# Two-layer graph network: the first layer's per-type sums stream past embedding matrices held as weights

## The chip, the cores and the metric

The kernel runs on one core of one Trainium2 chip. The time is the device time of one execution in microseconds (us); of several runs the median is given. The engines are PE (TensorE, matrix products; PEld is its weight load), DVE (VectorE), ACT (ScalarE), POOL (GpSimd) and SP (SyncE, which issues most DMA transfers).

## What is computed

12500 nodes with 16 features, 400000 edges sorted by target node, eight edge types. The first layer multiplies each edge's source row with its type's 16x16 matrix, sums the messages by target and feeds a gated unit; a normalisation follows, then a second layer over the same edges. The change touches the first layer's messages only:

```python
A = edge_emb[edge_type].reshape(-1, MSG_DIM, HID_DIM)
h_src = features[edge_src]
msg = jnp.einsum('emh,eh->em', A, h_src)
m = jax.ops.segment_sum(msg, edge_dst, num_segments=n_nodes)
gi = m @ w_ih.T + b_ih
gh = features @ w_hh.T + b_hh
...
h_new = (1.0 - z) * n + z * features
```

## The kernel before

The 400000 edges are cut into 128 lists of 3125 consecutive edges; each list has its own window of 128 target nodes. In a first stretch DVE sorts each list by source node, ACT counts the sorted edges in blocks of 128 source nodes (98 buckets), and the results go to DRAM. Then comes the first layer (functions `window_pe`, `window_act`, `window_dve`, `window_pool`, `window_sync`, one per engine), a stretch that computes the gates and the normalisation, and the second layer.

The first layer has two pieces of work, and each engine's program runs them in one written order. Engines wait for each other by semaphores that count steps (`hold` is a wait plus a count).

*Expansion* of bucket n (98 of them) gives every edge its source row. SP loads a row of places broadcast to all partitions into `A_RB` (L831; two buffers, so it waits until the degree passes over the bucket two before are done). DVE turns it into a 0/1 matrix by comparing it with the partition number (`transposed`, L998). PE multiplies it with the bucket's node rows in eight groups of eight products into two PSUM banks (`source_rows`, L918), ACT copies each group to `A_ZS` (L873), POOL scatters that to `zx` in DRAM (L799). ACT also adds the 0/1 matrix up along the free axis into the degrees (`degrees`, L879: two passes over 4096 elements). `slot_places` (L926, L865) prepares the places of a later bucket.

*Step* `it` (100 of them) takes 32 tiles of 128 edges, one tile of each of 32 lists: SP loads them from `zx` into `A_X` (L838). DVE makes the matrix of target places `A_W` (`places`, L1004) and the rows masked by type `A_XM` (`by_type`, L1017: three parts, because a f32 value is kept as three bf16 parts). PE multiplies `A_XM` with `A_W` in 32 x 3 products (`type_sums`, L940): for each list, 128 rows of (type, feature) by 128 target places. They go in eight chunks of 512 columns through two PSUM banks, and ACT copies each chunk to `A_GS` (L893). `place_counts` (L948) counts edges per place. One step later `messages` (L956) multiplies with the embeddings:

```python
def messages(it, y):
    hold(pe, f["g_sb"], EG * (it + 1) + 2)
    hold(pe, f["added"], it + 2)
    for k in range(KT):
        last = nc.tensor.matmul(banks[6][:, D * k:D * (k + 1)], aGS[:, y, P * k:P * (k + 1)], embC[:, :], start=True, stop=True)
    last.then_inc(f["y_ps"], 1)
```

Here the sums of a list are the stationary operand (128 columns to load) and the 128x16 matrix `embC` moves past them; the result, target places by features, lies in bank 6. DVE adds it to the window sums `A_win` (`add_sums`, L1025 for the counts and L1026).

A PE step is `source_rows(it + 10)`, `slot_places`, `messages(it - 1)`, `type_sums(it)`, `place_counts(it)`. An ACT step is the copies of the source rows, the place copy, the two degree passes, then the eight copies of the sums. A DVE step is `transposed(it + 11)`, `run_places`, `places(it)`, `by_type(it)`, `add_sums(it - 1)`. The first ten buckets are expanded before step 0. Steps 0 to 87 also expand a bucket, steps 88 to 99 do not. The steps stand in four pieces: a loop of 21 turns of four steps (L767), four steps written out, a loop of two turns of four steps without expansion (L772), and four steps written out. After the last step SP and ACT store the 128 windows from `A_win`.

Of the kernel before, what the change touches and what calls it, by code (L numbers as in the profile page):

```python
# [4 lines left out]
f32 = mybir.dt.float32  # L5
# [6 lines left out]
P = 128  # L12
# [80 lines left out]
def edge_network(nc, x, src, dst, etype, edge_emb, w_ih, w_hh, b_ih, b_hh, W1, b1, W2, b2, out):  # L93
# [3 lines left out]
    def sb(name, shape, dt):  # L97
        return ctx.enter_context(nc.sbuf_tensor(name, shape, dt))
# [23 lines left out]
    with ctx:  # L122
# [15 lines left out]
        embC = sb("embC", [P, D], f32)  # L138
# [60 lines left out]
        with ExitStack() as ph:  # L199
# [11 lines left out]
            aWin = sbX("A_win", [P, LISTS, D + 1], f32)  # L211
            aRB = sbX("A_RB", [P, 2, CAP * LISTS], bf16)
            ajunk = sbX("A_junk", [P, HC * LISTS], bf16)
            adeg = sbX("A_deg", [P, 2, BUCKETS], f32)
            aXB = sbX("A_XB", [P, 2, 3 * D], bf16)
            aZS = sbX("A_ZS", [P, 2, CAP * 3 * D], bf16)
# [49 lines left out]
        with ExitStack() as pg, nc.Block() as block:  # L266
# [58 lines left out]
            def _(act):  # L325
                n = 0
                act.wait_ge(s_wzero, 1)
                with nc.allow_non_contiguous_dma(reason="small transposed weights"):
                    for d, s in (
                        (embT[:, :], edge_emb.rearrange("t (m h) -> h (t m)", h=D)),  # L330
                        *((embC[D * i:D * (i + 1), :], edge_emb[i].rearrange("(m h) -> h m", h=D)) for i in range(TYPES)),
# [43 lines left out]
            def _(dve):  # L375
                nc.vector.memset(wg[:, :], 0.0)
                nc.vector.memset(W2bd[:, :], 0.0).then_inc(s_wzero, 1)
# [179 lines left out]
        with ExitStack() as ph:  # L557
# [3 lines left out]
            with ExitStack() as pg:  # L561
# [33 lines left out]
                "degc", "tile0", "tile1", "w", "xm", "g_ps", "g_sb", "d_ps", "y_ps", "added", "win", "wst")}  # L595
# [10 lines left out]
            with nc.Block() as block:  # L606
# [175 lines left out]
                def window_pool(pool):  # L782
# [8 lines left out]
                    def spread_rows(t, k):  # L791

                        n, u = QUADS * t + k, k % 2
                        nc.gpsimd.tensor_copy(aixc[:, u:u + 1], runI[:, bass.ds(n, 1)])
                        pool.drain()
                        hold(pool, f["e_sb"], EG * (n + 1) + 2)
                        if not isinstance(n, int) or n > 0:
                            hold(pool, f["scat"], 16 * n)
                        nc.gpsimd.indirect_dma_start(out=zx, out_offset=bass.IndirectOffsetOnAxis(ap=aixc[:, u:u + 1], axis=0), in_=aZS[:, u, :], in_offset=None).then_inc(f["scat"], 16)  # L799
# [59 lines left out]
                def window_act(act):  # L859
# [7 lines left out]
                    def source_rows(n, u):  # L867

                        for e in range(EG):
                            act.wait_ge(f["e_ps"], EG * (n + 1) + e + 1)  # L870
                            if e == 0 and (not isinstance(n, int) or n > 1):
                                hold(act, f["scat"], 16 * (n - 1))
                            nc.scalar.copy(aZS[:, u, ES * 3 * D * e:ES * 3 * D * (e + 1)], banks[e % 2][:, 0:ES * 3 * D]).then_inc(f["e_sb"], 1)  # L873

                    def degrees(n, u):

                        act.wait_ge(f["oht"], n + 1)
                        for h in range(2):
                            last = nc.scalar.activation(ajunk[:, :], aRB[:, u, HC * LISTS * h:HC * LISTS * (h + 1)], ACT.Identity, accum_out=adeg[:, h, bass.ds(n, 1)])  # L879
                            act.drain()  # L880
# [29 lines left out]
                def window_pe(pe):  # L910
# [40 lines left out]
                    def messages(it, y):  # L951
# [3 lines left out]
                        for k in range(KT):  # L955
                            last = nc.tensor.matmul(banks[6][:, D * k:D * (k + 1)], aGS[:, y, P * k:P * (k + 1)], embC[:, :], start=True, stop=True)  # L956
# [26 lines left out]
                    messages(ITERS - 1, 1)  # L983

                def window_dve(dve):
# [34 lines left out]
                    def add_sums(it, q):  # L1020
# [3 lines left out]
                        win = aWin[:, KT * q:KT * (q + 1), :]  # L1024
                        nc.vector.tensor_tensor(win[:, :, D:D + 1].rearrange("p k o -> p (k o)"), banks[5][:, 0:KT], win[:, :, D:D + 1].rearrange("p k o -> p (k o)"), ALU.add)  # L1025
                        nc.vector.tensor_tensor(win[:, :, 0:D], banks[6][:, :].rearrange("p (k m) -> p k m", m=D), win[:, :, 0:D], ALU.add)  # L1026
# [22 lines left out]
                    nc.vector.memset(aWin[:, :, :], 0.0)  # L1049
# [20 lines left out]
                    nc.vector.tensor_tensor(deg[:, :], adeg[:, 0, :], adeg[:, 1, :], ALU.add)  # L1070
# [985 lines left out]
```

## Time and profile before

| | us |
|---|---|
| median of three runs | 7127.31 (7125.02 to 7127.68) |
| the profiled execution | 7130.07 |
| its span from first to last instruction | 7128.3 |
| PE busy in the span | 4746.0 (67%) |
| weight loads busy | 4068.5 (57%) |
| DVE busy | 4532.8 (64%) |
| ACT busy | 3321.5 (47%) |
| product with the embeddings (L956), busy on PE | 1364.0 |

The busy shares are means over stretches with different bounds: the sort (to about 356 us) runs without PE, the first layer lies between about 535 and 3440 us, the second from about 3600 us on. What counts for this change is read from the first layer's stretch. A row of a timeline gives start, length, engine, line, operation, output and inputs, and in brackets the idle time before it and what ended that. The granted clock of PE is given as a share of 2.4 GHz; 0.50 is the lower level of 1.2 GHz.

### The profile page before, as it was taken

The numbers are of one execution on the slowest core, as the hardware profiler recorded it, in microseconds if no ns is written. First come the engines' busy times: TensorE is split into PE (matmuls) and PEld (weight loads), VectorE is DVE, ScalarE is ACT, GpSimd is POOL, SyncE is SP. The second block draws the span as 40 slices with busy tenths as digits, with TensorE's granted clock in tenths as the row PEclk, the third lists the DMA queues.
The fourth block names the chain that finished last, engine by engine and source line by source line (L and its number), as shares of the span: only waits on it lengthen the run. The fifth ranks groups of instructions, "written<-read, shape, count | busy, mean of one in ns | idle before, by whom it ended". The sixth has DMA issues, their size and how long they took to land. (4 is left out here: it accounts for less than half of the span.)

```text
span 7128.3 us, 189755 instructions
## 1 busy us (share of the span) xinstructions
PE 4746.0 (67%) x75203; PEld 4068.5 (57%) x75203; DVE 4532.8 (64%) x4592; ACT 3321.5 (47%) x4896; POOL 624.2 (9%) x794
## 2 busy tenths in 40 slices
PE   0002989898898988999435776666666667676630
PEld 0002888888888888899334554555455555454420
DVE  9902444444444444445133888999999999999961
ACT  5986555555555555542012444444444444444400
POOL 0002100000000000000000001111111111110010
PEclk9995666666666666666556777888887887787755
DMA  9305434443443443431127676777776777775422
GB/s 264 122 3 196 132 115 119 121 123 116 120 127 115 128 120 115 120 89 18 22 93 230 179 205 185 195 197 202 196 204 188 204 192 206 193 202 131 102 67 49
DMA packets 1517661, 1016.90 MB, mean 143 GB/s; under 512 B 1408792, under 2 KB 1409018, under 8 KB 1453031
## 3 DMA queue, kind: packets, MB, share of 16 engines
q1 hardware_dynamic: 1435320, 719.18, 39.0%
q0 software_dynamic: 45472, 260.14, 9.9%
q10 hardware_dynamic: 36102, 25.57, 1.4%
q8 instruction: 700, 11.47, 0.7%
q14 instruction: 67, 0.55, 0.0%
HBM read 715.71 MB, written 288.97 MB: 141 GB/s over the span
## 5 line engine op out<-in xcount | busy, mean ns | idle before, releaser
L956 PE MATMUL bank<-embC,A_GS 128*128 128x16 f32 x6464 | 1364.0, 369 | 18.1 <-issue 14.9
L956 PEld LDWEIGHTS bank<-embC,A_GS 128*128 128x128 f32 x6464 | 1356.0, 326 | 31.1 <-issue 30.8
L893 ACT COPY A_GS<-bank 128x512 f32<-128x512 f32 x800 | 468.7, 586 | 1057.3 <-PE bank L940 1035.5
L1025 DVE TENSOR_TENSOR A_win<-bank,A_win 128x32 f32<-128x32 f32 x101 | 21.5, 213 | 1348.9 <-PE bank L956 1348.5
L940 PE MATMUL bank<-A_W,A_XM 128*128 128x128 bf16 x9600 | 790.1, 254 | 13.5 <-DVEq L1018 2.0
L940 PEld LDWEIGHTS bank<-A_W,A_XM 128*128 128x128 bf16 x9600 | 759.3, 117 | 47.5 <-issue 41.1
L879 ACT ACTIVATE A_junk<-A_RB 128x4096 bf16<-128x4096 bf16 x196 | 708.7, 3616 | 13.2
L1017 DVE TENSOR_TENSOR A_XM<-A_X,A_MK 128x4096 bf16<-128x4096 bf16 x300 | 669.6, 2287 | 12.1 <-issue 7.7
L1740 PE MATMUL bank<-B_XB,B_RB 128*128 128x32 bf16 x18816 | 519.9, 179 | 163.0 <-issue 66.9
L1673 ACT ACTIVATE B_H<-bank,b1c 128x512 f32<-128x512 f32 x800 | 484.0, 688 | 267.7 <-PE bank L1770 267.7
L1740 PEld LDWEIGHTS bank<-B_XB,B_RB 128*128 128x128 bf16 x18816 | 500.7, 98 | 182.0 <-issue 177.8
L1717 PEld LDWEIGHTS bank<-B_Zp,B_W 128*128 128x128 bf16 x9696 | 265.0, 103 | 530.4 <-issue 529.5
L1717 PE MATMUL bank<-B_Zp,B_W 128*128 128x16 bf16 x9696 | 272.9, 173 | 436.4 <-DVE B_WinB L1835 434.3
L918 PE MATMUL bank<-A_XB,A_RB 128*128 128x48 bf16 x6272 | 303.5, 197 | 300.0 <-ACT A_ZS L873 130.5
L1678 ACT ACTIVATE B_V<-bank,b2c 128x512 f32<-128x512 f32 x200 | 137.5, 687 | 781.6 <-PE bank L1779 781.6
L1915 DVE TENSOR_TENSOR B_OH<-iota,B_relT 128x4096 bf16<-128x4096 bf16 x196 | 448.7, 2289 | 48.9 <-issue 28.1
L873 ACT CAST A_ZS<-bank 128x384 bf16<-128x384 f32 x784 | 341.7, 479 | 245.8 <-PE bank L918 240.3
L918 PEld LDWEIGHTS bank<-A_XB,A_RB 128*128 128x128 bf16 x6272 | 251.3, 105 | 346.9 <-issue 328.2
L1645 ACT COPY B_ZS<-bank 128x512 f32<-128x512 f32 x392 | 228.5, 586 | 415.8 <-PE bank L1740 314.3
L1779 PE MATMUL bank<-B_H,W2bd 128*32 128x512 f32 x1600 | 306.2, 847 | 151.3 <-ACT B_S L1638 100.9
L1751 PE MATMUL bank<-B_XPD,B_WT 128*128 128x32 bf16 x9600 | 268.7, 181 | 122.6 <-issue 110.2
L371 PE MATMUL bank<-identF,bad 128*1 128x128 f32 x1 | 0.4, 374 | 525.4 <-DVEq L503 525.4
(241 smaller groups left out, 7117.7 us busy)
## 6 DMA issues: line engine op xcount, KB each, us to landing
A_RB<-relt SPq DMA_DIRECT2D x98, 2048.0 KB, 7.4
B_RB<-relt SPq DMA_DIRECT2D x174, 1024.0 KB
B_WT<-reld SPq DMA_DIRECT2D x100, 1024.0 KB, 10.0
B_GB<-zs SPq DMA_DIRECT2D x100, 512.0 KB, 12.6
zd<-zeros SPq DMA_DIRECT2D x100, 384.0 KB
A_X<-zx SPq DMA_DIRECT2D x100, 384.0 KB, 8.9
zd<-B_Zp SPq DMA_DIRECT2D x100, 384.0 KB, 8.2
B_RB<-relt ACTq DMA_DIRECT2D x22, 1024.0 KB
```

The costliest lines, as they stand in the source:

```text
L873: nc.scalar.copy(aZS[:, u, ES * 3 * D * e:ES * 3 * D * (e + 1)], banks[e % 2][:, 0:ES * 3 * D]).then_inc(f["e_sb"], 1)
L879: last = nc.scalar.activation(ajunk[:, :], aRB[:, u, HC * LISTS * h:HC * LISTS * (h + 1)], ACT.Identity, accum_out=adeg[:, h, bass.ds(n, 1)])
L893: nc.scalar.copy(aGS[:, y, 512 * c:512 * (c + 1)], banks[2 + c % 2][:, :]).then_inc(f["g_sb"], 1)
L918: last = nc.tensor.matmul(banks[e % 2][:, 3 * D * j:3 * D * (j + 1)], aRB[:, u, P * (ES * e + j):P * (ES * e + j + 1)], aXB[:, u, :], star ...
L940: last = nc.tensor.matmul(banks[2 + c % 2][:, P * j:P * (j + 1)], aXM[:, y, i, k, :, :].rearrange("p t h -> p (t h)"), place_of(y, k), sta ...
L956: last = nc.tensor.matmul(banks[6][:, D * k:D * (k + 1)], aGS[:, y, P * k:P * (k + 1)], embC[:, :], start=True, stop=True)
L1017: nc.vector.tensor_tensor(aXM[:, y, i, :, :, :].rearrange("p k t (h i) -> p k t h i", i=2), part, mask, ALU.mult)
L1673: last = nc.scalar.activation(wHs[:, c, :], banks[c][:, :], ACT.Relu, bias=b1c[:, :])
L1717: last = nc.tensor.matmul(banks[7][:, D * k:D * (k + 1)], wW[:, y, k // 2, :, k % 2], wZp[:, y, 1, k, i, :], start=(i == 0), stop=(i == 2))
L1740: last = nc.tensor.matmul(banks[e % 2][:, 2 * D * j:2 * D * (j + 1)], wRB[:, e // 2, P * (CAP // QUADS * (e % 2) + j):P * (CAP // QUADS * ...
L1779: last = nc.tensor.matmul(banks[4][2 * D * c:2 * D * (c + 1), :], W2bd[:, :], wHs[:, c, :], start=True, stop=True)
L1915: nc.vector.tensor_tensor(wOH[:, v, :, :, :], iota2[:, :, :].unsqueeze(1).to_broadcast([P, CAP // 4, P, 2]), wrelT[:, u, CAP // 2 * v:CAP ...
```

## The change

The operands of `messages` change roles. `embC`, widened with zeros to 32 columns, is the stationary operand, and the sums in `A_GS` move past it, four lists (512 columns) a product. Each product fills 32 partitions of the output, so four of them stand in the four column groups of a bank; eight products fill banks 4 and 6. The messages come out turned, features by target places, and are summed so in `A_WT`; the counts have an array of their own, `A_cnt`. After the last step PE turns the sums by 32 transposes and DVE copies them into `A_win`, which now lies in the memory of `A_GS`. To make room, the scaled source rows `A_ZS` have one buffer instead of two (ACT waits for the scatter of the bucket before), and the degree passes are four over 2048 elements instead of two over 4096.

```diff
-        embC = sb("embC", [P, D], f32)
+        embC = sb("embC", [P, 2 * D], f32)
...
-            aWin = sbX("A_win", [P, LISTS, D + 1], f32)
+            aWin = aGS[:, 0, 0:LISTS * (D + 1)].rearrange("p (l w) -> p l w", w=D + 1)
+            aWT = sbX("A_WT", [P, QUADS, 2, 512], f32)
+            aCnt = sbX("A_cnt", [P, LISTS], f32)
...
-            ajunk = sbX("A_junk", [P, HC * LISTS], bf16)
-            adeg = sbX("A_deg", [P, 2, BUCKETS], f32)
+            ajunk = sbX("A_junk", [P, HC * LISTS // 2], bf16)
+            adeg = sbX("A_deg", [P, 4, BUCKETS], f32)
...
-            aZS = sbX("A_ZS", [P, 2, CAP * 3 * D], bf16)
+            aZS = sbX("A_ZS", [P, CAP * 3 * D], bf16)
...
+                nc.vector.memset(embC[:, :], 0.0)
...
-                            if e == 0 and (not isinstance(n, int) or n > 1):
-                                hold(act, f["scat"], 16 * (n - 1))
-                            nc.scalar.copy(aZS[:, u, ES * 3 * D * e:ES * 3 * D * (e + 1)], banks[e % 2][:, 0:ES * 3 * D]).then_inc(f["e_sb"], 1)
+                            if e == 0 and (not isinstance(n, int) or n > 0):
+                                hold(act, f["scat"], 16 * n)
+                            nc.scalar.copy(aZS[:, ES * 3 * D * e:ES * 3 * D * (e + 1)], banks[e % 2][:, 0:ES * 3 * D]).then_inc(f["e_sb"], 1)
...
-                        for h in range(2):
-                            last = nc.scalar.activation(ajunk[:, :], aRB[:, u, HC * LISTS * h:HC * LISTS * (h + 1)], ACT.Identity, accum_out=adeg[:, h, bass.ds(n, 1)])
+                        for h in range(4):
+                            last = nc.scalar.activation(ajunk[:, :], aRB[:, u, HC * LISTS // 2 * h:HC * LISTS // 2 * (h + 1)], ACT.Identity, accum_out=adeg[:, h, bass.ds(n, 1)])
...
-                        for k in range(KT):
-                            last = nc.tensor.matmul(banks[6][:, D * k:D * (k + 1)], aGS[:, y, P * k:P * (k + 1)], embC[:, :], start=True, stop=True)
+                        for c in range(EG):
+                            last = nc.tensor.matmul(banks[4 + c // 4 * 2][2 * D * (c % 4):2 * D * (c % 4 + 1), :], embC[:, :], aGS[:, y, 512 * c:512 * (c + 1)], start=True, stop=True)
...
+                    hold(pe, f["added"], ITERS + 2)
+                    for q in range(QUADS):
+                        for h in range(2):
+                            for j in range(QUADS):
+                                last = nc.tensor.transpose(banks[2 * q + h][:, P * j:P * (j + 1)], aWT[:, q, h, P * j:P * (j + 1)], identF[:, :])
+                            last.then_inc(f["t_ps"], 1)
...
-                        win = aWin[:, KT * q:KT * (q + 1), :]
-                        nc.vector.tensor_tensor(win[:, :, D:D + 1].rearrange("p k o -> p (k o)"), banks[5][:, 0:KT], win[:, :, D:D + 1].rearrange("p k o -> p (k o)"), ALU.add)
-                        nc.vector.tensor_tensor(win[:, :, 0:D], banks[6][:, :].rearrange("p (k m) -> p k m", m=D), win[:, :, 0:D], ALU.add)
+                        nc.vector.tensor_tensor(aCnt[:, KT * q:KT * (q + 1)], banks[5][:, 0:KT], aCnt[:, KT * q:KT * (q + 1)], ALU.add)
+                        for h in range(2):
+                            nc.vector.tensor_tensor(aWT[:, q, h, :], banks[4 + 2 * h][:, :], aWT[:, q, h, :], ALU.add)
...
-                    nc.vector.memset(aWin[:, :, :], 0.0)
+                    nc.vector.memset(aWT[:, :, :, :], 0.0)
+                    nc.vector.memset(aCnt[:, :], 0.0)
...
-                    nc.vector.tensor_tensor(deg[:, :], adeg[:, 0, :], adeg[:, 1, :], ALU.add)
+                    nc.vector.tensor_reduce(deg[:, :], adeg[:, :, :].rearrange("p h n -> p n h"), AX.X, ALU.add)
+                    nc.vector.tensor_copy(aWin[:, :, D:D + 1].rearrange("p l o -> p (l o)"), aCnt[:, :])
+                    for q in range(QUADS):
+                        for h in range(2):
+                            hold(dve, f["t_ps"], 2 * q + h + 1)
+                            lists = aWin[:, KT * q + KT // 2 * h:KT * q + KT // 2 * (h + 1), 0:D].rearrange("p (c j) m -> p j c m", c=QUADS)
+                            nc.vector.tensor_copy(lists, banks[2 * q + h][:, :].rearrange("p (j c w) -> p j c w", j=QUADS, c=QUADS)[:, :, :, 0:D])
```

PE's program in the middle of a step of the expanding loop, before, from the place product to the first sums by type (the output stands left of the arrow, the moving and the stationary operand right of it in no fixed order, then the shape; the L243 rows are the counting of waits):

```order
L243 REGISTER_ALU x2
L926 MATMUL bank<-identB,A_relE 64x128
L243 ISA
L243 REGISTER_ALU
L956 MATMUL bank<-embC,A_GS 128x16 x32
L243 REGISTER_ALU x3
L940 MATMUL bank<-A_W,A_XM 128x128 x24
```

The same place in the changed program, where lines stand three later:

```order
L245 REGISTER_ALU x2
L929 MATMUL bank<-identB,A_relE 64x128
L245 ISA
L245 REGISTER_ALU
L959 MATMUL bank<-A_GS,embC 32x512 x8
L245 REGISTER_ALU x3
L943 MATMUL bank<-A_W,A_XM 128x128 x24
```

Nothing changes its place there; 32 products of 16 columns have become 8 of 512. On DVE the end of a step and the start of the next, before:

```order
L1017 TENSOR_TENSOR A_XM<-A_X,A_MK 128x4096 x3
L243 REGISTER_ALU
L1025 TENSOR_TENSOR A_win<-bank,A_win 128x32
L1026 TENSOR_TENSOR A_win<-bank,A_win 128x32x16
L998 TENSOR_SCALAR A_RB<-A_RB,lane 128x8192
```

And in the changed program:

```order
L1026 TENSOR_TENSOR A_XM<-A_X,A_MK 128x4096 x3
L245 REGISTER_ALU
L1033 TENSOR_TENSOR A_cnt<-bank,A_cnt 128x32
L1035 TENSOR_TENSOR A_WT<-bank,A_WT 128x512 x2
L1007 TENSOR_SCALAR A_RB<-A_RB,lane 128x8192
```

One add of 512 elements per partition has become two, at the same place between the masked rows and the turn of the next row of places.

## Rows read from the trace of the kernel before

**Rows 1.** Busy time by stretch: stretch, length, then engines, clock, DMA share, GB/s.

```profile
1500.00:2000.00 500.00, 454.73 (x4575) 436.50 (x4573) 226.96 (x160) 279.53 (x372) 43.81 (x72) 0.64 0.42 122
```

**Rows 2.** Costliest groups on the page: busy us, mean ns, idle before, releaser.

```profile
L956 PE MATMUL bank<-embC,A_GS 128*128 128x16 f32 x6464 | 1364.0, 369 | 18.1 <-issue 14.9
L873 ACT CAST A_ZS<-bank 128x384 bf16<-128x384 f32 x784 | 341.7, 479 | 245.8 <-PE bank L918 240.3
L1026 DVE TENSOR_TENSOR A_win<-bank,A_win 128x512 f32<-128x512 f32 x101 | 68.9, 683 | 0.0
```

**Rows 3.** Timeline of PE: a jump's end, one step, the next jump's end.

```profile
1154.62 0.80 PE L918 MATMUL bank<-A_XB,A_RB 128*128 128x48 bf16 x16 [5.22 <-issue]
...
2026.50 0.60 PE L918 MATMUL bank<-A_XB,A_RB 128*128 128x48 bf16 x16
...
2031.01 13.81 PE L956 MATMUL bank<-embC,A_GS 128*128 128x16 f32 x64
2044.66 8.33 PE L940 MATMUL bank<-A_W,A_XM 128*128 128x128 bf16 x96
2052.83 0.94 PE L948 MATMUL bank<-onesB,A_W 128*128 128x1 bf16 x32
2058.98 0.80 PE L918 MATMUL bank<-A_XB,A_RB 128*128 128x48 bf16 x16 [5.21 <-issue]
```

**Rows 4.** Timeline of ACT in the same step.

```profile
2031.27 3.62 ACT L879 ACTIVATE A_junk<-A_RB 128x4096 bf16<-128x4096 bf16 x1
...
2035.13 3.62 ACT L879 ACTIVATE A_junk<-A_RB 128x4096 bf16<-128x4096 bf16 x1
...
2046.14 0.59 ACT L893 COPY A_GS<-bank 128x512 f32<-128x512 f32 x1 [7.30 <-PE bank L940]
...
2049.78 1.28 ACT L893 COPY A_GS<-bank 128x512 f32<-128x512 f32 x2 [0.50 <-PE bank L940]
2051.40 1.28 ACT L893 COPY A_GS<-bank 128x512 f32<-128x512 f32 x2 [0.35 <-PE bank L940]
```

**Rows 5.** Timeline of DVE in the same step.

```profile
2044.97 0.21 DVE L1025 TENSOR_TENSOR A_win<-bank,A_win 128x32 f32<-128x32 f32 x1 [12.84 <-PE bank L956]
...
2048.11 2.35 DVE L998 TENSOR_SCALAR A_RB<-A_RB,lane 128x8192 bf16<-128x8192 bf16 x1 [2.34 <-DMA A_RB<-relt]
...
2053.88 6.70 DVE L1017 TENSOR_TENSOR A_XM<-A_X,A_MK 128x4096 bf16<-128x4096 bf16 x3 [0.17 <-issue]
```

**Rows 6.** SP's timeline there; the page's DMA issues (KB, median us to landing).

```profile
2039.01 0.35 SPq L831 DMA_DIRECT2D A_RB<-relt  x1
...
A_RB<-relt SPq DMA_DIRECT2D x98, 2048.0 KB, 7.4
```

**Rows 7.** Stretches of 1 us, columns as in rows 1.

```profile
2043.50:2044.50 1.00, 1.00 (x7) 1.00 (x7) 0.00 (x0) 0.00 (x0) 0.00 (x0) 0.50 1.11 459
...
2049.50:2050.50 1.00, 0.94 (x17) 0.78 (x15) 1.00 (x2) 0.61 (x2) 0.00 (x0) 1.00 0.01 2
```

**Rows 8.** Timeline of PE in the second layer.

```profile
4518.12 1.06 PE L1779 MATMUL bank<-B_H,W2bd 128*32 128x512 f32 x8 [0.66 <-ACT B_S L1638]
...
4524.97 2.71 PE L1717 MATMUL bank<-B_Zp,B_W 128*128 128x16 bf16 x96 [4.71 <-DVE B_WinB L1835]
4527.60 1.94 PE L1779 MATMUL bank<-B_H,W2bd 128*32 128x512 f32 x8
```

**Rows 9.** Timeline of PE in steps 88, 92 (after the jump), the last messages.

```profile
3176.95 11.76 PE L956 MATMUL bank<-embC,A_GS 128*128 128x16 f32 x64 [0.24 <-issue]
...
3259.75 12.56 PE L956 MATMUL bank<-embC,A_GS 128*128 128x16 f32 x64 [0.30 <-issue]
...
3426.87 12.45 PE L956 MATMUL bank<-embC,A_GS 128*128 128x16 f32 x64 [0.21 <-issue]
```

**Rows 10.** A memset ahead of the steps (DVE timeline); the scatter's landing times (L799).

```profile
537.28 1.87 DVE L1049 MEMSET A_win<- 128x2176 f32 x1 [0.40 <-issue]
...
DMA to landing us min/median/max: 4.0/4.1/12.1
```

More of the change, by code:

```diff
@@ L330, in _ @@
                         (embT[:, :], edge_emb.rearrange("t (m h) -> h (t m)", h=D)),
-                        *((embC[D * i:D * (i + 1), :], edge_emb[i].rearrange("(m h) -> h m", h=D)) for i in range(TYPES)),
+                        *((embC[D * i:D * (i + 1), 0:D], edge_emb[i].rearrange("(m h) -> h m", h=D)) for i in range(TYPES)),
                         (wg[0:D, 0:48], w_ih.rearrange("c m -> m c")),
@@ L594, in edge_network @@
                 "keyt", "keyf", "sr0", "sr1", "rel", "r_ps", "relr", "relw0", "relw1", "rb0", "rb1", "xb0", "xb1", "oht", "e_ps", "e_sb", "scat",
-                "degc", "tile0", "tile1", "w", "xm", "g_ps", "g_sb", "d_ps", "y_ps", "added", "win", "wst")}
+                "degc", "tile0", "tile1", "w", "xm", "g_ps", "g_sb", "d_ps", "y_ps", "added", "win", "wst", "t_ps")}
             s = either(f, (
@@ L798, in spread_rows @@
                             hold(pool, f["scat"], 16 * n)
-                        nc.gpsimd.indirect_dma_start(out=zx, out_offset=bass.IndirectOffsetOnAxis(ap=aixc[:, u:u + 1], axis=0), in_=aZS[:, u, :], in_offset=None).then_inc(f["scat"], 16)
+                        nc.gpsimd.indirect_dma_start(out=zx, out_offset=bass.IndirectOffsetOnAxis(ap=aixc[:, u:u + 1], axis=0), in_=aZS[:, :], in_offset=None).then_inc(f["scat"], 16)
                     def step(it, t, q, expand):
```

## The prediction

> **What bounds the kernel now.** I first read the busy time by stretch [rows 1]: in 500 us of the first layer's main stretch PE is busy 454.73 us, DVE 226.96, ACT 279.53, at a granted clock of 0.64 and a DMA share of 0.42. PE is the bound there. Among the groups the costliest is the product with the embeddings, 1364.0 us in 6464 pieces, 0.211 us each [rows 2]. Then one step on PE in order of time [rows 3]: source rows from 2026.50, messages 13.81 us from 2031.01, sums by type 8.33 from 2044.66, counts, and the next step's source rows only at 2058.98, after 5.21 us of "issue", because there the loop jumps back. Eight turns lie between the two jumps shown, so a turn (four steps) takes (2058.98 - 1154.62) / 8 = 113.0 us. ACT [rows 4] does its two degree passes under the messages, ends them at about 2039.0 and then waits 7.30 us for PE. DVE [rows 5] waits 12.84 us for the messages and then 2.34 us for the next row of places. That row is loaded by SP at 2039.01 [rows 6], when the degree passes have freed its buffer, so 9.1 us before DVE uses it; the median to landing is 7.4 us.
>
> **Messages.** 32 stationary loads of 128 columns with 16 columns moving become 8 products of 512 columns with a stationary of 32. In the records a f32 product is two pieces, so 64 become 16; the matrices are still loaded 16 times a step. The shape exists already: the second layer's 128*32 product, eight pieces over four column groups, takes 1.06 us and 1.94 us [rows 8]. Twice that is 2.1 to 3.9 us; I take 3.0. So 13.8 becomes 3.0, a step loses 10.8 us on PE, and the question is how much of it the next waits take back.
>
> The change switches PE's shape twice in a step. At 4527.60 the 128*32 product starts while the group before it, 2.71 us from 4524.97, is just ending [rows 8]: no gap; the largest gap shown there, 0.66 us, ends on ACT. The Trainium skill speaks against the change here: "TensorEngine Tiling (Array Packing)", Key Properties, says that a change of tiling mode drains the engine. With the 0.66 us gap taken for such a drain, twice a step, it would cost 1.3 us in each of the twelve last steps, 16 us in all, and nothing elsewhere, where the stall below covers it; the trace disagrees, and the sum takes none.
>
> **Degree passes.** Two passes over 4096 become four over 2048. From 0.59 us for a copy of 512 [rows 4] and 479 ns for one of 384 elements [rows 2] an ACT instruction has about 0.15 us that does not scale; half of the 3.62 us pass is then about 1.89 us. The second pass starts 3.86 us after the first [rows 4], 0.24 more than its 3.62. Four times (1.89 + 0.24) is 8.5 instead of 7.7: +0.8 us. From the start of source rows to the load of the next row it was 2039.01 - 2026.50 = 12.5; now 13.3.
>
> **The expanding steps.** Two loops decide once messages are short.
> The first lies within a step: source rows to the end of the degree passes 13.3, then copies of the two chunks already summed (0.7, one 0.59 us copy and its handover), six more chunks at 8.33 / 8 = 1.04 us, counts 0.9: 21.1 us. PE can't sum further ahead, since the sums use two banks and ACT empties them after its degree passes. What covered those passes on PE was the long messages block.
> The second goes over two steps: degree passes done, the row's load lands after 7.4 to 9.1 us, DVE turns it, makes places and masked rows (2048.11 to 2060.58, 12.5 us [rows 5]), PE sums them by type and counts (2044.66 to the end of counts 2053.77, 9.1), the next source rows and degree passes (13.3). Together 42.3 to 44.0, so 21.2 to 22.0 a step. I take 21.5: both loops give nearly the same, and the load is nearer its median. PE then stalls some 4 to 5 us between messages and sums.
> DVE gets one more 0.68 us add of 512 [rows 2]; it does it after the masked rows while the load is on its way, 7 us before that lands, so nothing. ACT's scaled rows now have one buffer: source rows of a step wait for the scatter of the step before. It is issued about 6 us into a step and lands after 4.1 us, at most 12.1 [rows 10]; the next copies start 21 us in: nothing. If that cover went, ACT would be late by the difference.
>
> **The jump.** 5.2 us fall at every jump of the expanding loop [rows 3]. The later loop, without source rows, also jumps once, and there only 0.30 us pass [rows 9]. What differs in PE's program is the length: from the counts in rows 3 a turn of the long loop has 4 x (64 + 64 + 96 + 32 + 1) x 2 = 2056 loads and products, one of the short loop 4 x (64 + 96 + 32) x 2 = 1536; the changed loop has 4 x (64 + 16 + 96 + 32 + 1) x 2 = 1672. I read it as code that is fetched anew when the loop is too long to stay. The bounds are 0.3 and 5.2; 1672 is nearer to the loop that stays, so I take 0.3.
> A turn is then 4 x 21.5 + 0.3 = 86.3 us, 26.7 less than 113.0. I count 21 of 22 turns and nothing for the first, whose start the opening sets: 561 us.
>
> **The twelve last steps** have no source rows, degree passes or row loads. From 3176.95 to 3426.87 [rows 9] they take 249.9, or 20.8 us each, and one messages block of 12.45 follows. After the change PE needs 3.0 + 8.2 + 0.9 + 0.2 = 12.3; DVE needs 12.5 - 2.35 (the turn of the row) + 1.9 (three adds and the drain) = 12.0, close behind. 12 x 8.5 = 102, and 9.4 for the last block.
>
> **What is added.** Ten opening steps, at most 10 x 0.8 = 8 us. The memset of the turned sums is 4096 long where the one it replaces has 2176 and takes 1.87 us [rows 10], so +1.7. At the end 32 f32 transposes, each a load of 128 columns like a piece of today's messages at 0.211 us [rows 2], 6.8, and the last copy out, about 0.7 us: 7.5. Between 0, if all hid, and 17; I see no cover at the two ends and take 17.
>
> **Sum.** 561 + 102 + 9 - 17 = 655 us. The profiled execution took 7130.1 us, 2.8 more than the median of the runs, 7127.3; 7127.3 - 655 = **6472 us**.
>
> **Rivals.**
> *The jump stays* (chance 0.27). For it: 1672 is still over 1536, and where the limit lies no row shows. It costs 4.9 us at each of 20 jumps, 98 us: 6570.
> *The clock stays low through the sums* (0.10). A stretch before the sums runs at 0.50 and one 5 us into them at 1.00 [rows 7]: PE speeds up within them. Chunks take 10.2 us in all at 1.28 each (the pace shown by ACT's waits 0.69 + 0.59 [rows 4]), 8.3 as they are. With a new stall of 5 us in front, the rise could come after they end: +1.9 in the second loop, +1 a step, 84 steps: 6556. The Trainium skill, "TensorE: Matmul & The Clock Gate", Loop structure matters more than you think, has a rule of that kind: waits between bursts of products let the engine go cold. The trace bears it out in part: in rows 8 a block after 4.71 us of idle is followed by the slow 1.94 us.
> *The clock is high* (0.12). The narrow blocks, under which it was 0.50, are gone, and dense ones stand in their place. Chunks at the pace that ACT's copies show later in the sums, (2051.40 - 2049.78) / 2 = 0.81 [rows 4], take 6.5 us: -0.85 a step, 84 steps, 71 us: 6401.
> *Column groups don't overlap* (0.02), the one that ends slower: eight pieces in 1.94 us are two rounds of four, 0.97 a round [rows 8]; sixteen pieces one after another at that price are 15.5 us, 1.7 more than today's 13.8. Over 100 blocks that is 170 us, and 17 are added: 7314. It decides from 13.8 us a block on; rows 8 speak against it, as eight pieces in 1.06 us could not run singly at that price.
> *The stall moves elsewhere*, DVE or DMA bounding at 24 to 26 us a step (0.04): about 6700 to 6850. Against it: DVE's own work is some 14.5 us a step (12.5 and 1.9), the DMA share 0.42.
>
> **How the numbers follow.** The forecast has 0.45; its own range, from the load's and the chunks' bounds, is 6420 to 6540. With the low clock, the high clock and the staying jump the range is 6390 to 6640; the two last rivals and mixtures of slow cases lie outside. A difference under 0.2%, 14 us, can't be told from none. Slower by more than that needs the overlap to fail: 0.02, with 0.01 for no change; faster 0.97.
>
> **What would show it.** Right: the messages group at about 300 us in some 1616 pieces, DVE's wait for messages gone and a wait of 7 to 8 us for the row of places in its stead, PE idle before the sums by 4 to 5 us waiting for DVE or ACT, turns of 86 us, jumps of 0.3 us. Turns of 91 with 5 us at the jump say that the program is still too long; a messages block over 4 us that the shape's price is wrong; a step near 25 us that a wait was overlooked. Wrong altogether would be PE still busy over nine tenths.

## The result and the profile after

The changed kernel takes **6633.38 us** (median of 4 runs, 6631.09 to 6643.31) against 7126.77: a ratio of 0.9311 [0.9295, 0.9327]. The time lies in the range given, 161 us above the 6472 that were forecast. The profiled execution took 6634.63, its span is 6632.8. The first layer's output is issued at 2946.80 where it was at 3441.41: those 494.6 us are the whole gain, so what stands behind the first layer takes as long as it did.

The main stretch, in the view and columns of [rows 1]:

```profile
1500.00:2000.00 500.00, 326.35 (x4381) 248.85 (x4385) 281.50 (x210) 336.95 (x522) 85.57 (x83) 0.71 0.48 141
```

PE's busy time has fallen from 454.73 to 326.35 of 500 us and no engine is near full: the stretch is now bound by waits. The groups that answer to [rows 2], from the page of the kernel after:

```profile
L943 PE MATMUL bank<-A_W,A_XM 128*128 128x128 bf16 x9600 | 791.1, 254 | 418.9 <-DVEq L1027 238.3
L1007 DVE TENSOR_SCALAR A_RB<-A_RB,lane 128x8192 bf16<-128x8192 bf16 x98 | 230.6, 2353 | 846.0 <-DMA A_RB<-relt 846.0
L882 ACT ACTIVATE A_junk<-A_RB 128x2048 bf16<-128x2048 bf16 x392 | 748.6, 1910 | 41.2 <-issue 4.8
L921 PE MATMUL bank<-A_XB,A_RB 128*128 128x48 bf16 x6272 | 311.4, 201 | 417.6 <-issue 205.7
L959 PE MATMUL bank<-A_GS,embC 128*32 128x512 f32 x1616 | 322.1, 936 | 18.5 <-issue 13.3
```

The messages (L959) went from 1364.0 us to 322.1, 3.2 a block. In the place of that work stand idle times: 418.9 before the sums by type and 417.6 before the source rows, of which 205.7 are "issue". DVE waits 78.3 us for the messages in all, where it waited 1348.5, and 846.0 for the row of places.

PE in order of time, as [rows 3]: the end of one jump, then a step, the next jump and the step behind it.

```profile
1181.19 0.80 PE L921 MATMUL bank<-A_XB,A_RB 128*128 128x48 bf16 x16 [6.39 <-issue]
...
2014.27 0.60 PE L921 MATMUL bank<-A_XB,A_RB 128*128 128x48 bf16 x16
...
2017.98 0.82 PE L921 MATMUL bank<-A_XB,A_RB 128*128 128x48 bf16 x16 [2.18 <-issue]
...
2021.25 3.44 PE L959 MATMUL bank<-A_GS,embC 128*32 128x512 f32 x16 [0.24 <-issue]
2028.11 7.65 PE L943 MATMUL bank<-A_W,A_XM 128*128 128x128 bf16 x96 [3.43 <-DVEq L1027]
2035.60 0.94 PE L951 MATMUL bank<-onesB,A_W 128*128 128x1 bf16 x32
2043.31 0.80 PE L921 MATMUL bank<-A_XB,A_RB 128*128 128x48 bf16 x16 [6.77 <-issue]
...
2048.34 3.55 PE L959 MATMUL bank<-A_GS,embC 128*32 128x512 f32 x16 [0.29 <-issue]
2051.81 0.41 PE L943 MATMUL bank<-A_W,A_XM 128*128 128x128 bf16 x4
```

Nine turns lie between 1181.19 and 2043.31, so a turn takes 95.8 us where it took 113.0 and 86.3 were forecast. The jump is still there, and dearer: 6.77 us where [rows 3] have 5.21. There is also a wait for "issue" (idle time for which the profile shows no other engine) in the middle of a step's source rows, 2.18 us at 2017.98. At 2048.34 + 3.55 the messages end just as the sums start: no gap is seen where the shape changes.

ACT, SP and DVE in the same step, as [rows 4 to 6]:

```profile
2021.33 1.91 ACT L882 ACTIVATE A_junk<-A_RB 128x2048 bf16<-128x2048 bf16 x1
...
2023.48 1.91 ACT L882 ACTIVATE A_junk<-A_RB 128x2048 bf16<-128x2048 bf16 x1
...
2029.60 0.19 ACT L882 ACTIVATION_READ_ACCUMULATOR A_junk<-A_RB  x1
```

```profile
2029.96 0.35 SPq L834 DMA_DIRECT2D A_RB<-relt  x1
```

```profile
2036.94 2.35 DVE L1007 TENSOR_SCALAR A_RB<-A_RB,lane 128x8192 bf16<-128x8192 bf16 x1 [7.45 <-DMA A_RB<-relt]
...
2042.71 6.70 DVE L1026 TENSOR_TENSOR A_XM<-A_X,A_MK 128x4096 bf16<-128x4096 bf16 x3 [0.17 <-issue]
2052.06 0.19 DVE L1033 TENSOR_TENSOR A_cnt<-bank,A_cnt 128x32 f32<-128x32 f32 x1 [2.65 <-PE bank L959]
```

This is the second loop of the prediction: the passes end at 2029.79, the row is loaded at 2029.96, DVE gets it 7.0 us later, has the masked rows 12.5 us after that, and PE sums them. The passes follow each other at 2.15 us (1.91 and 0.24; forecast 1.89 and 0.24).

What PE waited for, in total (us, times, longest), from the table of waits; DVEq is DVE's sequencer, which counts a finished step:

```profile
PE bank L943 <- DVEq L1027: 238.3, 76, 12.4
PE bank L921 <- issue: 205.7, 56, 7.6
PE bank L943 <- ACT A_GS L896: 170.4, 55, 6.2
```

Before the sums PE waits 76 times for DVE and 55 times for ACT: two loops of nearly the same length, as forecast. The middle line has no forecast that fits it.

The later steps and the end of the layer, which answer to [rows 9]:

```profile
2795.32 1.92 PE L959 MATMUL bank<-A_GS,embC 128*32 128x512 f32 x16 [0.24 <-issue]
...
2938.11 1.92 PE L959 MATMUL bank<-A_GS,embC 128*32 128x512 f32 x16
2941.78 3.69 PE L991 MATMUL bank<-identF,A_WT 128*128 128x128 f32 x32 [1.74 <-DVEq L1036]
```

Twelve steps take 142.8 us, 11.9 each (20.8 before, 12.3 forecast), the last messages 1.92 (12.45 before), the 32 transposes 3.69 (6.8 forecast).

### The profile page after: what moved, and what is told of

The parts are those of the page before. It is cut to its first block and busy times, and to the rows that moved or that the text cites. A ratio compares the mean times of both kernels' runs of the same rounds, so it can differ in the third digit from the quotient of the medians.

```text
span 6632.8 us, 181001 instructions
## 1 busy us (share of the span) xinstructions
PE 3721.3 (56%) x70387; PEld 2795.2 (42%) x70387; DVE 4596.7 (69%) x4704; ACT 3375.2 (51%) x5288; POOL 768.7 (12%) x794
## 5 line engine op out<-in xcount | busy, mean ns | idle before, releaser
L943 PE MATMUL bank<-A_W,A_XM 128*128 128x128 bf16 x9600 | 791.1, 254 | 418.9 <-DVEq L1027 238.3
L943 PEld LDWEIGHTS bank<-A_W,A_XM 128*128 128x128 bf16 x9600 | 739.3, 115 | 593.1 <-issue 588.9
L1007 DVE TENSOR_SCALAR A_RB<-A_RB,lane 128x8192 bf16<-128x8192 bf16 x98 | 230.6, 2353 | 846.0 <-DMA A_RB<-relt 846.0
L882 ACT ACTIVATE A_junk<-A_RB 128x2048 bf16<-128x2048 bf16 x392 | 748.6, 1910 | 41.2 <-issue 4.8
L1756 PE MATMUL bank<-B_XB,B_RB 128*128 128x32 bf16 x18816 | 514.4, 179 | 118.6 <-ACT B_ZS L1661 55.1
L1756 PEld LDWEIGHTS bank<-B_XB,B_RB 128*128 128x128 bf16 x18816 | 497.2, 97 | 135.9 <-issue 129.0
L1733 PE MATMUL bank<-B_Zp,B_W 128*128 128x16 bf16 x9696 | 275.0, 173 | 486.7 <-DVE B_WinB L1851 473.9
L921 PE MATMUL bank<-A_XB,A_RB 128*128 128x48 bf16 x6272 | 311.4, 201 | 417.6 <-issue 205.7
L1733 PEld LDWEIGHTS bank<-B_Zp,B_W 128*128 128x128 bf16 x9696 | 266.2, 103 | 580.5 <-issue 580.2
L921 PEld LDWEIGHTS bank<-A_XB,A_RB 128*128 128x128 bf16 x6272 | 261.1, 107 | 462.3 <-issue 449.8
L802 POOL DMA_INDIRECT zx<-A_ZS,A_ixc x98 | 179.4, 1831 | 1539.9 <-ACT A_ZS L876 909.7
L1767 PE MATMUL bank<-B_XPD,B_WT 128*128 128x32 bf16 x9600 | 269.8, 181 | 117.6 <-issue 103.8
L1907 DVE TENSOR_SCALAR B_RB<-B_RB,lane 128x4096 bf16<-128x4096 bf16 x196 | 243.7, 1281 | 129.2 <-DMA B_RB<-relt 128.9
L959 PE MATMUL bank<-A_GS,embC 128*32 128x512 f32 x1616 | 322.1, 936 | 18.5 <-issue 13.3
```

The source lines that it names most:

```text
L921: last = nc.tensor.matmul(banks[e % 2][:, 3 * D * j:3 * D * (j + 1)], aRB[:, u, P * (ES * e + j):P * (ES * e + j + 1)], aXB[:, u, :], star ...
L943: last = nc.tensor.matmul(banks[2 + c % 2][:, P * j:P * (j + 1)], aXM[:, y, i, k, :, :].rearrange("p t h -> p (t h)"), place_of(y, k), sta ...
L959: last = nc.tensor.matmul(banks[4 + c // 4 * 2][2 * D * (c % 4):2 * D * (c % 4 + 1), :], embC[:, :], aGS[:, y, 512 * c:512 * (c + 1)], sta ...
L1733: last = nc.tensor.matmul(banks[7][:, D * k:D * (k + 1)], wW[:, y, k // 2, :, k % 2], wZp[:, y, 1, k, i, :], start=(i == 0), stop=(i == 2))
L1756: last = nc.tensor.matmul(banks[e % 2][:, 2 * D * j:2 * D * (j + 1)], wRB[:, e // 2, P * (CAP // QUADS * (e % 2) + j):P * (CAP // QUADS * ...
```

## The experiments

**The jump first.** The theory was that PE's turn of four steps is too long to stay where PE fetches its instructions from, so each jump and some places in the turn wait for the fetch. The rival: the time lies in the two loops, and they are longer than forecast. The edit writes PE's loop as two steps a turn; each instruction stays.

```diff
-                    steps(pe, step)
+                    with pe.Fori(0, 2 * (LAST - 1)) as s2:
+                        for y in range(2):
+                            step(2 * s2 + y, s2, y, True)
...
```

> The changed kernel with PE's expanding loop written as two steps a turn (42 turns) instead of four (21 turns); nothing else. Theory (program length): PE idles 6.8 us at each of 20 jumps and 2.2 us or less at some fetches within a turn, because a turn of 1672 loads and products does not stay in the instruction store; 836 do, so each jump costs 0.3 us as in the loop without expansion. A turn of four steps falls from 95.6 us to about 87, 21 turns: about 180 us less, 6455 us. Rival (cover): the idle time at the jump only replaces the stall before the sums by type, and the loop over two steps through the row of places sets the pace anyway: at most 40 us less, 6590 to 6633 us.

Measured: **6435.4 us**, 0.9033 [0.9018, 0.9048], 198 us less. PE's timeline, around the two ends of a step:

```profile
2035.10 7.71 PE L943 MATMUL bank<-A_W,A_XM 128*128 128x128 bf16 x96 [4.55 <-DVEq L1036]
2042.65 0.94 PE L951 MATMUL bank<-onesB,A_W 128*128 128x1 bf16 x32
2044.10 0.61 PE L921 MATMUL bank<-A_XB,A_RB 128*128 128x48 bf16 x16 [0.52 <-issue]
```

A jump now costs 0.52 us, and the stall before the sums is 4.55, the 4 to 5 that were forecast. From one type-sums block to the next a step takes 21.56 us on average over steps 4 to 84 (23.91 in the changed kernel), against 21.5 forecast. In the table of waits "issue" before L921 has fallen from 205.7 us to 24.4, and the line for DVE has grown:

```profile
PE bank L921 <- issue: 24.4, 38, 2.9
PE bank L943 <- DVEq L1036: 384.2, 97, 12.5
```

**The same edit on the kernel before.**

> The kernel before with the same edit, so what the change is worth when neither kernel pays for jumps. PE is busy nearly all the time there, so 20 jumps of 5.2 us become 0.3: theory (program length) about 98 us less, 7029 us. If code is fetched in time anyway: 7127 us.

Measured: 7031.91, 0.9875 [0.9858, 0.9891]. That is 89 us less than the kernel before in the same runs (7120.57), or 95 less than the 7126.77 above; 82 of them lie ahead of the issue of the first layer's output. So the jump was worth about half as much there: of 104.0 us of "issue" before L918, 99 fall on the 20 jumps, 4.95 each, and next to nothing within the turn. In the changed kernel the edit is worth 198, 189 of them ahead of the output.

**Is it length?** In the changed kernel with its four steps a turn, 32 products for the counts are replaced by 4, which shortens the turn from 1672 to 1448 loads and products. This kernel leaves the counts out: the columns hold other numbers.

```diff
-                        for k in range(KT):
-                            last = nc.tensor.matmul(banks[5][:, k:k + 1], place_of(y, k), onesB[:, :], start=True, stop=True)
+                        for k in range(0, KT, 8):
+                            last = nc.tensor.matmul(banks[5][:, k:k + 8], place_of(y, k), iotaB[:, 0:8], start=True, stop=True)
```

> The changed kernel, still four steps a turn on PE, but the counts of places are made by 4 products of 8 columns instead of 32 of one (the counts themselves are then left out: the columns hold other numbers). A turn has 4 x (64 + 16 + 96 + 4 + 1) x 2 = 1448 loads and products instead of 1672, below the 1536 that stay in the loop without expansion. Theory (length): jumps of 0.3 us although a turn still has four steps, about 6430 us, and some 0.8 us a step less where the counts lie on the path (70 us): 6360 to 6440. Rival (four steps a turn, not the length, make the jump dear): jumps of 6 to 7 us stay, 6560 to 6640 us.

Measured: 6423.83, 0.9015 [0.8997, 0.9032]. PE's timeline at a turn's end:

```profile
2055.52 0.24 PE L951 MATMUL bank<-iotaB,A_W 128*128 128x8 bf16 x4
2056.33 0.60 PE L921 MATMUL bank<-A_XB,A_RB 128*128 128x48 bf16 x16 [0.57 <-issue]
```

Four steps a turn jump in 0.57 us once the turn is shorter. That it is the length, not the number of steps or the jump itself, is shown.

That the wait is for the fetch of instructions can be read from the pages too. They count the packets of the instruction queue, 16 KB each (queue, packets, MB, share of 16 engines): the kernel before, the same with two steps a turn, the changed kernel, the same with two steps a turn, and with the shorter turn of four steps:

```profile
q8 instruction: 700, 11.47, 0.7%
...
q8 instruction: 474, 7.77, 0.5%
...
q8 instruction: 652, 10.68, 0.7%
...
q8 instruction: 469, 7.68, 0.5%
...
q8 instruction: 476, 7.80, 0.5%
```

The shorter turns save 226 packets in the kernel before and 183 or 176 in the changed one, about 11 and 9 for each of the 20 jumps. Most of the packets that remain fall in the second layer, whose turns have 3456 loads and products.

The shorter counts save 0.94 - 0.24 = 0.7 us a step of PE's work, and the first layer's output is issued 45 us earlier than with two steps a turn (2713 and 2758). The part behind it, which the edit does not touch, took 43 us longer in this run, so the totals nearly agree.

**The two loops.** The rest starts from two steps a turn. Theory: the loop within a step (ACT copies the sums out of two banks after its passes) and the loop over two steps (the row's load, DVE, the sums) are equally long, so that opening one alone gives little. The first is opened by four banks for the sums:

```diff
-                            hold(pe, f["g_sb"], EG * it + c + 1)
+                            if c == 2 and n is not None:
+                                hold(pe, f["e_sb"], EG * (n + 1) + 2)
+                            if c >= QUADS:
+                                hold(pe, f["g_sb"], EG * it + c - 1)
...
-                                    last = nc.tensor.matmul(banks[2 + c % 2]
+                                    last = nc.tensor.matmul(banks[(2, 3, 0, 1)[c % 4]]
```

(ACT copies from the same banks, and source rows wait until banks 0 and 1 are empty.) The second is opened on DVE by places and masked rows ahead of the next row's turn, so that they don't wait for that row's load:

```diff
+                        places(it, q % 2)
+                        by_type(it, t, q)
                         if expand:
...
-                        places(it, q % 2)
-                        by_type(it, t, q)
                         add_sums(it - 1, (q - 1) % QUADS)
```

Four banks alone:

> The changed kernel with two steps a turn on PE, and the sums by type in four banks (2, 3, 0, 1) instead of two, so that PE can finish four chunks while ACT still does its degree passes. Theory (two loops): this opens the loop within a step only; the one over two steps (row of places loaded after the degree passes, turned, masked rows, sums, next degree passes) still gives about 21.5 us a step. Little gain over two steps a turn alone: 0 to 1 us a step, 0 to 80 us. Rival (ACT alone is the bound, through the banks): 2 us a step or more, over 160 us less than two steps a turn alone.

Measured: 6432.43, 0.903 [0.9015, 0.9045].

The order alone:

> The changed kernel with two steps a turn on PE, and on DVE the masked rows of a step made before the next row of places is turned, so that they no longer wait for its load. Theory (two loops): this opens the loop over two steps only; the one within a step (degree passes, then six chunks through two banks) still gives about 21 us. Gain over two steps a turn alone 0 to 1 us a step, 0 to 80 us. Rival (the row of places alone is the bound): 2 us a step or more, over 160 us less.

Measured: 6432.65, 0.9031 [0.9016, 0.9046].

Both:

> Two steps a turn on PE, four banks for the sums by type, and masked rows before the turned row, all at once. Theory (two loops of nearly equal length): each edit alone brought nothing because the other loop held; together they leave ACT (copies of source rows 4.7, place copy 0.3, degree passes 8.5, eight copies of the sums 4.8, so 18.3 us a step) and PE (about 17) as bounds: 18.5 to 19.5 us a step instead of 21.6, 84 steps, 180 to 260 us less than two steps a turn alone: 6180 to 6255 us. Rival (another wait of 21.5 us, for example the DMA transfers, holds the step): 6400 to 6435 us.

Measured: 6323.28, 0.8876 [0.8861, 0.889]. The waits before the sums with four banks, and with the order:

```profile
PE bank L946 <- DVEq L1040: 400.8, 98, 12.7
```

```profile
PE bank L943 <- ACT A_GS L896: 415.5, 87, 6.2
```

Opening either gives 3 us, which lies within the spread of the runs, and what is then waited for before the sums is the other loop alone: DVE in 98 cases, or ACT in 87. Together they give 112 us. With four banks only the loop over two steps is left, and a step takes 21.29 us over steps 4 to 84; with the order only the loop within a step is left, and it takes 21.63; with neither edit it takes 21.56. That the loops are two and nearly equal is shown. The size was missed: I had expected 180 to 260.

The totals hide a part. In the profiled executions the first layer's output is issued at 2758 us with two steps a turn, at 2729 with four banks, at 2753 with the order and at 2626 with both: 30, 6 and 132 us earlier. The part behind it, which no edit here touches, took 3679, 3703, 3681 and 3708 us. PE's "issue" waits there, at the three lines L1767, L1756 and L1733 of the changed kernel, add up to 127 us with two steps a turn and to 200 with four banks. Why they differ for the same instructions is not shown. PE with both, one block of sums:

```profile
2040.37 2.94 PE L946 MATMUL bank<-A_W,A_XM 128*128 128x128 bf16 x48
2046.66 4.50 PE L946 MATMUL bank<-A_W,A_XM 128*128 128x128 bf16 x48 [3.35 <-ACT A_GS L896]
```

Four chunks go ahead of ACT's copies; the other four still wait for it, 3.35 us, and then run slower: 4.50 us where the first four took 2.94. The step is 20.21 us on average.

**The same on the kernel before** (two steps a turn, four banks, the order):

> The kernel before with the same three edits as pairs_both. Theory: there PE is the bound in every step and both loops lie under its long messages block, so the two further edits bring nothing: 7015 to 7035 us, as two steps a turn alone (7032). Rival (the loops held the kernel before too): more than 50 us less.

Measured: 7034.12, 0.9874 [0.9857, 0.989], within 3 us of two steps a turn alone. Where PE is the bound, neither loop counts.

**The degree passes as a cost.** Two steps a turn, with eight passes over 1024 in the place of four over 2048 (`A_junk` and `A_deg` are sized to match):

```diff
...
-                        for h in range(4):
-                            last = nc.scalar.activation(ajunk[:, :], aRB[:, u, HC * LISTS // 2 * h:HC * LISTS // 2 * (h + 1)], ACT.Identity, accum_out=adeg[:, h, bass.ds(n, 1)])
+                        for h in range(8):
+                            last = nc.scalar.activation(ajunk[:, :], aRB[:, u, HC * LISTS // 4 * h:HC * LISTS // 4 * (h + 1)], ACT.Identity, accum_out=adeg[:, h, bass.ds(n, 1)])
```

> The changed kernel with two steps a turn on PE and the degree passes as eight over 1024 elements instead of four over 2048: four more passes' fixed cost, 4 x (0.15 + 0.24) = 1.6 us a step on ACT. Theory (the degree passes lie in both loops, once in each): the loop within a step grows by 1.6, the one over two steps by 0.8 a step, so 0.8 to 1.6 us a step over 84 steps and up to 16 us in the opening: 70 to 150 us more than 6435. By the same reading the split that the change made cost about half of that. Rival (ACT has slack there): within 10 us of 6435.

Measured: 6569.32, 0.9223 [0.9208, 0.9239], 134 more than two steps a turn. ACT's timeline:

```profile
2001.42 1.06 ACT L882 ACTIVATE A_junk<-A_RB 128x1024 bf16<-128x1024 bf16 x1
...
2002.71 1.06 ACT L882 ACTIVATE A_junk<-A_RB 128x1024 bf16<-128x1024 bf16 x1
```

Eight at 1.29 us are 10.3 where four at 2.15 are 8.6: 1.7 a step. The step grew from 21.56 to 22.79 over steps 4 to 84, by 1.2, so some seven tenths of the added time lie on the path. The change's own split of two passes into four adds 4 x 2.15 - 2 x 3.86 = 0.9 a step; by the same share it costs some 55 us, an estimate, since undoing it was not tried.

**Passes behind the copies.** Of the four passes, ACT does one (then two) after it has copied the sums out, in the kernel with both loops opened:

```diff
...
-                            degrees(it + LEAD, y)
+                            degrees(it + LEAD, y, 0, 3)
                         hold(act, f["y_ps"], it + 1)
                         for c in range(EG):
...
+                        if expand:
+                            degrees(it + LEAD, y, 3, 4)
```

> As pairs_both, and one of the four degree passes of a step is done after the copies of the sums instead of before them. Theory (ACT is the bound there, 17.5 to 18 us of work in a step of 20.2, and idles 1.2 to 1.5 us between the last copy of the sums and the first source rows, and about 1.5 us where the last four chunks come at PE's pace): the pass fills the first gap, PE waits 2.1 us less for the banks; 1 to 2 us a step less, 84 steps, 6155 to 6240 us. Rival (the load of the row of places, which waits for the last pass, then comes too late for DVE): as pairs_both or slower, over 6320.

Measured: **6106.1 us**, 0.8569 [0.855, 0.8588], 217 less than both loops opened, beyond what was expected. This is the best version, ahead of the kernel before and the changed one.

> As late1 with two of the four passes after the copies. Theory: ACT's gap is already filled by one; the second delays the copies of the next source rows by 2 us and takes away PE's wait for the banks, so about as late1, within 60 us. Rival (the later load of the row of places decides): slower than late1 by 1 us a step or more, over 84 us.

Measured: 6188.66, 0.8685 [0.8668, 0.8702]: 82 more than one pass, between the values of the two theories. The trace decides more than the time. PE's waits with one late pass, and with two:

```profile
PE bank L925 <- ACT A_ZS L876: 216.2, 293, 5.4
PE bank L950 <- DVEq L1044: 39.5, 12, 9.7
```

```profile
PE bank L925 <- ACT A_ZS L876: 405.4, 293, 5.5
PE bank L950 <- DVEq L1044: 43.1, 13, 9.6
```

The second pass delays ACT's copies of the source rows, for which PE then waits 189 us more, while its wait for DVE before the sums hardly moves. So the later row of places is not what made it slower. PE with one late pass:

```profile
2013.41 3.35 PE L950 MATMUL bank<-A_W,A_XM 128*128 128x128 bf16 x48
2017.41 2.93 PE L950 MATMUL bank<-A_W,A_XM 128*128 128x128 bf16 x48 [0.65 <-ACT A_GS L898]
```

The wait for ACT fell from 3.35 to 0.65, and the four chunks behind it from 4.50 to 2.93. Those two blocks as stretches (columns as in [rows 1]), first with both loops opened, then with one late pass:

```profile
2046.66:2051.10 4.44, 4.44 (x53) 4.44 (x53) 4.44 (x3) 2.99 (x6) 0.00 (x0) 0.62 1.03 380
```

```profile
2017.41:2020.30 2.89, 2.89 (x53) 2.89 (x54) 2.64 (x2) 2.87 (x6) 2.08 (x2) 1.00 0.00 0
```

After 3.35 us of idle time the granted clock is 0.62 on average over the chunks, a mean of both levels; after 0.65 it is 1.00. The DMA share differs too, 1.03 and 0.00. That the transfers don't hold the clock down is seen in two other blocks of the same chunks, one with both loops opened, after 2.82 us of idle time, and one with one late pass, after 1.96:

```profile
2007.78:2010.71 2.93, 2.93 (x55) 2.93 (x55) 2.93 (x2) 2.87 (x6) 0.00 (x0) 1.00 1.03 408
```

```profile
791.30:795.71 4.41, 4.41 (x55) 4.41 (x56) 4.14 (x3) 2.98 (x6) 2.07 (x2) 0.62 0.05 7
```

The clock is high at a DMA share of 1.03 and low at 0.05. The second block also shows that the idle time just ahead does not decide alone. Over steps 4 to 84 the wait fell from 3.23 to 1.01 us on average, and the four chunks behind it from 4.35 to 2.95, at a mean granted clock of 0.65 and 1.00. So the shorter stall paid twice, 2.2 us a step for the wait and 1.4 for the clock. The step fell by 2.7, from 20.21 to 17.52; the rest came back, mostly as PE's wait for ACT before the source rows (128.9 us in all with both loops opened, 216.2 with one late pass). A longer stretch of the best version, 1000 us of the expanding steps:

```profile
1000.00:2000.00 1000.00, 781.18 (x11954) 574.46 (x11952) 774.38 (x576) 898.25 (x1429) 195.60 (x228) 0.82 0.67 192
```

ACT is now busy 898 of 1000 us, the engine nearest to full.

## Why the prediction was right, and where it was off

**The bound and the messages: right.** 13.8 us a block became 3.2 on average; 3.0 was taken, between 2.1 and 3.9. At a granted clock of 1.00 a block takes 1.92, as in the last steps; in the expanding steps nearly all took 2.8 to 3.64.

**The two loops: right.** 21.5 us a step was forecast and 21.56 measured, once the jump no longer hides it. The wait did move from the messages to the row of places, and the stall before the sums is 4.55. That the loops are nearly equal and two was shown by opening each.

**The jump: the step that failed.** The prediction put it thus: "1672 is nearer to the loop that stays, so I take 0.3." A turn of 1672 loads and products does not stay. Nor does the rival's price, the old 5.2 us, suffice: with it a turn would be 91.2, and it is 95.8. Two things were missed. The 20 jumps took 5.85 to 7.59 us, 6.66 on average, where those of the kernel before took 4.67 to 5.30. And within the turn PE also waits for instructions at other places, as the 2.18 us above. By the table of waits "issue" before L921 is 205.7 us where the forecast has 20 x 0.3 = 6: some 133 at the jumps, 65 within the turns and 7 in the opening. Giving PE a short turn left 24.4 of it and returned 198 us of the time.

That 6633 lies within the range, 7 us under its top, is luck in part. The top was there for a jump that stays, with 6570 as its figure; the jump and the waits within the turn cost twice the 98 us which that rival had.

What made the jump dearer than before is open. In the gaps the transfers differ (columns as in [rows 1]), in the kernel before and then in two jumps of the changed one:

```profile
2053.77:2058.98 5.21, 0.00 (x1) 0.03 (x1) 5.10 (x3) 0.00 (x0) 0.00 (x0) 0.73 0.04 6
```

```profile
2036.54:2043.31 6.77, 0.00 (x1) 0.03 (x1) 6.01 (x5) 0.00 (x0) 0.00 (x0) 0.61 0.53 62
1749.69:1755.55 5.86, 0.00 (x0) 0.03 (x1) 5.50 (x5) 0.00 (x0) 0.00 (x0) 0.64 0.15 15
```

The DMA share is 0.04 in the first, 0.53 in the second and 0.15 in the third, so the dearer jump goes with more transfers. The trace's packets of the instruction queue add that the first fetch of a jump starts within 0.3 us of PE's falling idle in the kernel before, and 0.48 to 2.14 us after it in the changed one (1.37 in the second row); the later it starts, the longer the jump. No run changed the transfers alone. The Trainium skill, "Runtime: NRT & Kernel Launch", Instruction fetch mechanics, says that a taken branch to a target outside the current window forces a DMA fetch before execution goes on, which agrees with the rows and the packets. The same section gives TensorE's memory as 2048 instructions; if all of it served the jump back, a turn of 1672 loads and products with its 186 other records (waits, register instructions and the branch) would have stayed, and the 6.77 us contradict that.

**The balance.** 6633 - 6472 = 161. From the first sums by type of step 4 to those of step 88, the 21 turns that were counted, the time fell from 2353 us to 1991, by 362 where 561 were forecast: 199 too little. Two steps a turn brought 188 of these back. What went better is 37: the opening, taken at +8 us, brought the first sums at 715.87 where they were at 720.52, which is 13, and the first turn, counted as no gain, went from 114.6 to 90.2, which is 24. From step 88 to the output the forecast holds to within 2 us.

**The twelve last steps: right**, 11.9 against 12.3.

**The other rivals.** *Low clock through the sums*: not as such (of its price, the waits of 0.69 stand in ACT's timeline of the kernel before at 2047.42 and 2048.70, not among the rows of [rows 4]). The block at 2028.11 takes 7.65 us in spite of 3.43 us of idle time, less than the 8.33 of [rows 3]. But the mechanism exists: 4.50 against 2.93 us for the same 48 products. *High clock*: partly, 0.71 against 0.64 over the main stretch. *Column groups don't overlap*: no, 3.2 us a block against 15.5. *The drain at a change of tiling mode*, against which 1.3 us a step were weighed: the rows at 2048.34 and 2051.81 show no gap, so the trace again shows no such cost. *The scatter with one buffer*: the trace has no wait of ACT for it, as forecast.

## What to carry to other kernels

When a change shortens a loop, count the loads and products of its turn and price the backward jump by its own row; if the profile shows "issue" of several us at a turn's end, halve the turn before anything else, since here that gave 198 us without a change in the work. The packets of the instruction queue on the page tell whether the fetch has gone. Where two loops are computed to within a microsecond of each other, expect nothing from opening one, and measure them opened together. Judge such an edit by the stretch that it touches: here the part behind the first layer differed by up to 43 us from a comparable run with no edit in it. After the removal of a bound, look for work with no reader in the same step (here a degree pass) that stands ahead of the copies another engine waits for: moving a quarter of it behind them gave 217 us on top of the 112 for both loops.

## What the hardware showed that was not expected

- A turn of 836, 1448 or 1536 loads and products on PE jumps in 0.52, 0.57 or 0.30 us; one of 1672 in 5.9 to 7.6, one of 2056 in 4.7 to 5.3. The limit lies between 1536 and 1672. The turn of 1672 also waits within itself, some 65 us in all; that of 2056 hardly does.
- With the turn too long, the instruction queue moved 183 packets of 16 KB more in the changed kernel and 226 more in the kernel before.
- The jump of the shorter of the two turns that don't stay was the dearer one, 6.66 against 4.95 us on average, and its first fetch started up to 2.1 us after PE fell idle.
- The same 48 products took 2.93 us after 0.65 us of idle time and 4.50 after 3.35, at granted clocks of 1.00 and 0.62. A DMA share of 1.03 did not keep the clock from 1.00, nor did one of 0.05 keep it from 0.62.
